# Pads' scatter ahead of the last group's rows, and a second layer norm in per-tile operations

## The edit

The pads' scatter is issued ahead of the last group's eight scatters. In the second norm of the token stages VectorE no longer writes the centred rows: it writes the negated mean (8 columns), ScalarE takes the squares of h2 with that as bias, and VectorE makes the normed rows from h2 in eight operations, one per tile, that add the negated mean and multiply by the reciprocal of the deviation. `h_back` gets a wait, so that h2 isn't overwritten before it is read.

```diff
-        ssum2 = sb("ssum2", [P, 3, TILES])
+        ssum2 = sb("ssum2", [P, 4, TILES])
...
                 pool.wait_ge(s_rows, ROWS * (g + 1))
                 pool.wait_ge(s_pos, POS * (g + 1))
+                if g == GROUPS - 1:
+                    pad_ends()
                 for t in range(TILES):
                     nc.gpsimd.indirect_dma_start(
                         slots, bass.IndirectOffsetOnAxis(posi[home(g)][:, t:t + 1], 0),
                         rows[home(g)][:, t, :], None).then_inc(s_sent[home(g)], 16)
-            pad_ends()
...
+            def minus_mean(g, sums, s_ln):
+                v.wait_ge(s_ln, LN * g + 1)
+                v.tensor_scalar(sums[:, 3, :], sums[:, 0, :], -1.0 / C, None, ALU.mult).then_inc(s_ln, 1)
+
...
             def center2(g):
-                center(g, xc2, ssum2, s_ln2)
+                if later(g):
+                    v.wait_ge(s_sq2, SQ * g)
+                minus_mean(g, ssum2, s_ln2)
...
-                scaled(g, xc2, hn2[:], ssum2, s_ln2, s_turn2)
+                v.wait_ge(s_ln2, LN * g + 3)
+                if later(g):
+                    v.wait_ge(s_turn2, g)
+                for t in range(TILES):
+                    m = v.tensor_scalar(hn2[:, t, :], h2[:, home(g)][:, t, :], ssum2[:, 3, t:t + 1],
+                                        ssum2[:, 2, t:t + 1], ALU.add, ALU.mult)
+                m.then_inc(s_ln2, 1)
...
+            def squares_around(g, sq_, sums, s_sq):
+                for t in range(TILES):
+                    act.activation(sq_[:, t, :], h2[:, home(g)][:, t, :], ACT.Square,
+                                   bias=sums[:, 3, t:t + 1], accum_out=sums[:, 1, t:t + 1]).then_inc(s_sq, 1)
+                act.wait_ge(s_sq, SQ * g + TILES)
...
-                squares(g, xc2, sq2, ssum2, s_sq2)
+                squares_around(g, sq2, ssum2, s_sq2)
...
                 act.wait_ge(s_htok, g + 1)
+                if g >= HOMES:
+                    act.wait_ge(s_ln2, LN * (g + 1 - HOMES))
```

## What the kernel has to compute

```python
def _layernorm(x, axis=-1, eps=1e-05):
    m = jnp.mean(x, axis=axis, keepdims=True)
    v = jnp.var(x, axis=axis, keepdims=True)
    return (x - m) / jnp.sqrt(v + eps)

h = tok(x)                                  # batch norm, depthwise 3x3 convolution, linear
h = concatenate([cls_tok, h], axis=1)
h = h + attn(_layernorm(h))                 # out = ((q k^T / 8) * M) v, M = 0.99 ** (i - j), causal
h = h + ffn(_layernorm(h))

# ffn, on xf = the normed rows:
logits = xf @ Wr + br
topk_logits, topk_idx = jax.lax.top_k(logits, 2)
gates = jax.nn.softmax(topk_logits, axis=1)
...
for e in range(64):
    y = jax.nn.relu(xf @ W1[e] + b1[e]) @ W2[e] + b2[e]
    out = out + combine[:, e:e + 1] * y
```

## The kernel as it stood

| | |
|---|---|
| median of 3 runs | 771.16 us (770.06 to 773.34) |
| profiled execution, its own time | 767.01 us |
| its span | 765.2 us |
| mean granted TensorE clock | 0.932 |
| PE busy | 626.4 us (82%) |
| DVE busy | 563.6 us (74%) |
| ACT busy | 464.7 us (61%) |
| POOL busy | 463.6 us (61%) |

### Its profile

The page is one execution under the profiler, slowest core; times in us unless marked ns, Lnnn a source line. Parts: engine busy times, 40 slices in busy tenths (PEclk is TensorE's granted clock), DMA queues, the critical chain, the costliest instruction groups (busy, mean ns, idle before and its releaser), DMA issues.

```text
span 765.2 us, 18341 instructions
## 1 busy us (share of the span) xinstructions
PE 626.4 (82%) x4942; PEld 422.0 (55%) x4942; DVE 563.6 (74%) x2451; ACT 464.7 (61%) x1591; POOL 463.6 (61%) x457
## 2 busy tenths in 40 slices
PE   2599889999999865729999989889999999888900
PEld 1244556656665554427677655555577777656600
DVE  5245899999999998856677778877298998767700
ACT  3568766666667653427899867767266666545300
POOL 0000355566648555666777777777377777777775
PEclk9889999999999987768999999999999999999965
DMA  8312299991000172042443233321422233223200
GB/s 286 95 30 48 54 241 160 176 163 43 23 18 20 45 322 46 26 110 69 98 93 81 73 77 76 80 51 24 117 69 77 73 80 80 68 77 81 68 16 1
DMA packets 85738, 65.67 MB, mean 86 GB/s; under 512 B 35280, under 2 KB 77038, under 8 KB 85341
## 3 DMA queue, kind: packets, MB, share of 16 engines
q1 hardware_dynamic: 70622, 45.78, 28.3%
q0 software_dynamic: 14464, 18.94, 8.6%
q10 hardware_dynamic: 576, 0.07, 0.1%
HBM read 30.33 MB, written 33.24 MB: 83 GB/s over the span
## 4 chain that ended last, share of the span: by engine, by line
PE 34%; POOL 15%; issue 12%; SPq 11%; DVE 10%; ACT 10%; DMA 6%; ACTq 1%; POOLq 0%; DVEq 0%
POOL out L626 13%; PE ps_conv L692 10%; SPq L536 9%; PE ps_turn L826 5%; PE ps_k L857 2%; PE ps_q L857 2%; PE ps_v L781 2%; PE ps_o L764 2%; PE ps_o L771 2%; ACT img L1672 2%; ACT img L1682 2%; PE ps_q L727 2%; DMA img<-img 2%; DVE ssum L1189 1%; DVE am L1244 1%
## 5 line engine op out<-in xcount | busy, mean ns | idle before, releaser
L602 POOL DMA_INDIRECT slot_rows<-rows,posi x128 | 143.5, 1121 | 138.3 <-DVE rows L1166 101.6
L626 POOL DMA_INDIRECT out<-img,ydst x160 | 156.5, 978 | 59.8 <-issue 46.3
L617 POOL DMA_INDIRECT second_rows<-img,ydst x160 | 156.9, 981 | 55.7 <-issue 44.2
L1498 DVE SCALAR_TENSOR_TENSOR img<-b2s,img 64x64 f32<-64x64 f32 (+1 forms) x544 | 148.6, 284 | 38.7 <-ACT img L1672 24.0
L826 PE MATMUL ps_turn<-kc 128*128 128x512 f32 x284 | 155.6, 644 | 0.0
L1712 ACT COPY work<-wall 128x192 f32 x216 | 58.5, 347 | 31.3 <-issue 21.9
L1597 ACT ACTIVATE norms<-norms 128x64 f32<-128x64 f32 x256 | 61.6, 243 | 18.6 <-DVE norms L1201 18.5
L1672 ACT ACTIVATE img<-img 128x64 f32<-128x64 f32 x160 | 56.8, 426 | 0.0
L826 PEld LDWEIGHTS ps_turn<-kc 128*128 128x128 f32 x284 | 46.9, 199 | 12.9 <-issue 11.7
L692 PE MATMUL ps_conv<-img,wtap 128*64 128x512 f32 x192 | 47.3, 645 | 4.2 <-DMA img<-img 4.2
L1682 ACT COPY img<-ps_conv 65x512 f32<-65x512 f32 x40 | 23.1, 578 | 41.3 <-PE ps_conv L839 41.3
(11 more groups left out here) (276 smaller groups left out, 1372.9 us busy)
## 6 DMA issues: line engine op xcount, KB each, us to landing
second_rows<-empty SPq DMA_DIRECT2D x1, 10800.0 KB, 84.3
img<-second_rows SPq DMA_DIRECT2D x40, 270.0 KB
wall<-experts SPq DMA_DIRECT2D x1, 6144.0 KB, 19.1
img<-slot_rows SPq DMA_DIRECT2D x96, 35.5 KB
second_rows<-img,ydst POOLq DMA_INDIRECT x160, 2.3
out<-img,ydst POOLq DMA_INDIRECT x160
img<-slot_rows SPq DMA_DIRECT2D x128, 17.8 KB
work<-x SPq DMA_DIRECT2D x4, 512.0 KB, 6.7
```

The costliest lines, as they stand in the source:

```text
L602: nc.gpsimd.indirect_dma_start(slots, bass.IndirectOffsetOnAxis(posi[home(g)][:, t:t + 1], 0), rows[home(g)][:, t, :], None).then_inc(s_se ...
L617: nc.gpsimd.indirect_dma_start(slots1, bass.IndirectOffsetOnAxis(ydst[r][:, k:k + 1], 0), xin[r][:, k, :], None, bounds_check=last_slot, o ...
L626: nc.gpsimd.indirect_dma_start(out_rows, bass.IndirectOffsetOnAxis(ydst[r][:, k:k + 1], 0), xin[r][:, k, ACC:ROW1], None, bounds_check=las ...
L1498: m = v.scalar_tensor_tensor(acc, b2s[half, bass.ds(e, C)], weight(block_)[half], acc, ALU.mult, ALU.add)
```

## On the chip

Slower: a run takes 2.3% more time than it did.

| | before | after |
|---|---|---|
| median | 772.04 us (4 runs, 770.06 to 773.34) | 788.25 us (4 runs, 787.46 to 792.0) |
| ratio | | 1.023, 95% interval 1.0202 to 1.0258 |
| profiled execution | 767.01 us, span 765.2 | 787.99 us, span 786.2 |
| pads' index begun | 317.0 | 343.0 |
| scatters of pass a, first and last issue | 330.5, 541.8 | 356.1, 561.0 |

The kernel is 2.3% slower: 18 us by the ratio, 16 by the medians. A ratio with its interval is an estimate from the runs, and not the quotient of the two medians; so both are given where they differ. One more run of the kernel before, at 772.92 us, joins the three told above.

What follows compares the result with a forecast made beforehand. The pads' scatter was taken to set the gap between token and expert stages, and mostly TensorE to carry the token stages' chain. Sum: 771.2 - 9.5 (pads) + 1.5 (norm) = 763 us, range 757 to 769.

Steps and rivals of the forecast that it cites:

- a gain of 8 to 10 us from the pads: Between token and expert stages: the pads' scatter issued earlier removes nearly all of a 10.2 us delay; 9.5 us in the sum.
- a loss of 1 to 2 us from the norm: Token stages, second norm: per-tile scaling in place of centring adds 0.1 us for each of 16 groups; 1.5 us in the sum.
- between 0 and 0.9 us more per group: VectorE in the token stages: the range of added time from dropping the centring and splitting the scaling into eight.
- 0.34 us of slack: VectorE's idle time before the sum of the first norm, where the chain touches it, taken to absorb added work.
- The low end: VectorE's scaling: eight per-tile operations priced like eight per-tile maxima, 1.10 us, so 0 us more per group.
- its squares 0.5 us sooner: ScalarE in the token stages: the squares begin 0.5 us earlier, which was said not to be on the chain.
- 10.2 us by which the pads land earlier: Pads' scatter moved ahead of the last group's eight: starts at about 318.7, lands near 328.0, nearly all of it gained.
- The idle time of ScalarE: Before the expert stages: ScalarE stands idle 10.01 us before staging unit 3, and would be free for it at 329.2.
- the length of the chain through the landing: From the scatter's issue at 328.95 through 9.24 us of DMA, SyncE's loads and a load, to TensorE at 342.85.
- a way to the other side: Token stages: scalings at 0.25 us each make VectorE the limit, 11 us added, 6 us gained: 776 us; slower given 0.07.

## Afterwards

### Why the prediction was wrong

The main cause: the new norm made a loop over VectorE, ScalarE and TensorE's attention longer than the one that had set the pace, which ran through TensorE's convolution. A group of the token stages took 16.96 us instead of 15.53. With the norm alone the kernel took 798.0 us against 772.9, ratio 1.028. Two parts make it up. Eight scalings of 128x64 hold VectorE for 1.79 us where one operation on 128x512 held it for 0.60; with one operation in their place the changed kernel took 774.9 us (ratio 1.0008 to before, against 1.023). And a square with a bias column takes ScalarE 0.34 us instead of 0.24; without that bias the changed kernel took 778.4 us (ratio 1.0087). With both costs taken out it took 763.4 us (ratio 0.9889), and its period was 15.53 us again, TensorE's.

The forecast was a gain of 8 to 10 us from the pads and a loss of 1 to 2 us from the norm, 763 us in all. The steps, one by one:

- The forecast gave VectorE between 0 and 0.9 us more per group, with 0.34 us of slack to absorb it, and took 0.1 us per group, 1 to 2 us in all, as the loss. This is the term that failed: the loss was 1.43 us per group, and 22 us (by the ratio) to 25 us (by the medians) with the norm alone. VectorE's own balance is 1.79 - 0.60 for the scaling and 0.53 less for the centring (0.61 to 0.08), +0.66 us: inside the range, but 0.32 us beyond the slack, and the rest of the 1.43 came by ScalarE, below. One lone tensor_scalar on 64 columns with a column operand had a duration of 0.25 us; eight of the new ones came at 0.22 each. The low end had been drawn from eight maxima at 1.10 us, an operation without column operands. The Trainium skill (VectorE: DVE Perf Modes, The TRN2 errata) says that a large tile pays the latency between instructions once and many small tiles pay it per tile. The trace is in line with that, with 0.60 us against 1.79 for the same elements; but the eight maxima, just as small, took 1.10, so part of the price may be the column operands, and no run here separates the two.

- The forecast had ScalarE begin its squares 0.5 us sooner, off the chain. Both halves are wrong, and without this step the loss could not be sized. The squares begin no sooner: in both kernels the first one starts 0.51 us after the start of the copy of the rows of the group before, right behind it. And they were 0.1 us from the chain: in the kernel before, the root ended at 201.93 and the reciprocal that needs it began at 202.03. The bias wasn't priced at all. Eight squares and the step to the root grew from 2.05 to 2.78 us, +0.73. The page of before had the price, in two lines:

```profile
L1597 ACT ACTIVATE norms<-norms 128x64 f32<-128x64 f32 x256 | 61.6, 243 | 18.6 <-DVE norms L1201 18.5
L1672 ACT ACTIVATE img<-img 128x64 f32<-128x64 f32 x160 | 56.8, 426 | 0.0
```

The second is the expert stages' residual, another function on the same shape with a scale column and a bias column; the first is the square with neither. The difference is 183 ns, an estimate of 90 ns for each column. The Trainium skill (ScalarE: Activation LUTs, What ACT_TABLE_LOAD costs) states about 93 ns for each pointer operand of an ACTIVATE. The trace agrees, with 335 against 242 ns.

- The sum that should have been made goes round the loop: squares, root, reciprocal, scaling, one-hots, the first norm's sum, and by attention to the squares of the next group. It gained 0.73 + 1.19 = 1.92 us. It had 0.34 us of slack ahead of the first norm's sum and 0.10 ahead of the reciprocal. That leaves 1.48, and 1.43 was measured. The 0.53 us saved on the centring lies on VectorE ahead of the wait for ScalarE, and only lengthened that wait, to 1.03 us. In the period the two costs don't add up: 0.72 us came back without the bias and 1.18 with the scaling in one operation, but only 1.43 with both, down to TensorE's loop. The times are too coarse to show this: 11 and 17 us came back alone, and 26 together, by the ratios.

- The token stages ended 26.0 us later in the profiled runs, where 15 periods of 1.43 make 21.5. Of the other 4.5 us, 2.6 lie in the first four periods, 72.9 us in place of 64.5. In 100 to 120 us the granted clock was 0.86 in the changed kernel and 1.00 before; whether that is their cause wasn't tried.

- Of the 10.2 us by which the pads land earlier, 8 to 10 were forecast as gain. That the move helps was right, the size wrong. With the move alone the kernel took 769.6 us against 772.9, ratio 0.9943, 4.4 us less (1.3 to 7.4). The pads did start right at their index (1.7 us after it was begun, against 12.0). But GpSimd issues 160 scatters in pass a, one each 1.27 us or so, some 203 us of the 211.3 that they took. It had rows and scatters to issue while ScalarE stood idle for 10 us, and itself waited only 6.2 us. That wait went in both kernels with the move, and the scatters of pass a took 204.9 us; with the norm changed and the pads in their old place they took 211.6. The idle time of ScalarE and the length of the chain through the landing had been read as the gain. That GpSimd's scatters set the pace of all that follows is argued, not shown: in 350 to 535 us of the kernel before, 36% of the chain is one line of SyncE's queue and 5% GpSimd's scatters (15% of it with the move alone), and the pause between the two passes varied from 12.3 to 17.6 us over all the profiles. Behind the new norm the medians put the move's worth at 10 us (798.0 to 788.3), the ratios at 4.

- The forecast named a way to the other side: each scaling at its full 0.25 us, VectorE as the limit, 0.7 us per group and 11 us in all, with 6 us gained from the pads, 776 us. It had the right stage and one of the two causes. It lacked the bias of the squares, and without the bias the kernel took 778.4 us; with it, 788.

### What to carry to other kernels

Before an operation is split by tiles, take the engine time of each small operation with the same operands (every per-partition column on ScalarE cost 0.09 us here, and each small VectorE operation 0.22 us), and follow it through each loop that the steady state has: slack is what each loop lacks to the longest, and not what is idle on one engine. Work removed ahead of a wait for another engine bought nothing here, and the longer work of that other engine landed on the loop nearly in full. Where a wait at a stage boundary is removed, look for the gain in the idle time of the engine with the most work behind it (GpSimd's 6.2 us), before that of the engine that visibly stands (ScalarE's 10).

### What the runs showed of the hardware

In the profile of the pads' move alone the token stages, which that edit leaves as they were, took 7.4 us longer (pads' index begun at 324.4 against 317.0). One stop of TensorE and what followed it is where. The matmuls, and then the windows (busy us of PE, PEld, DVE, ACT, POOL, with counts; then the granted clock, the DMA share and GB/s):

```profile
181.09 0.82 PE L782 MATMUL ps_v<-wq,work 128*128 128x128 f32 x5
185.24 1.01 PE L782 MATMUL ps_v<-wq,work 128*128 128x128 f32 x3 [3.33 <-issue]
```

```profile
180.00:186.00 6.00, 2.55 (x20) 1.95 (x17) 2.48 (x3) 1.78 (x3) 0.00 (x0) 0.83 1.20 136
186.00:190.00 4.00, 4.00 (x16) 2.44 (x16) 3.54 (x16) 2.00 (x6) 1.71 (x2) 0.50 0.88 113
```

TensorE stood for 3.33 us in the midst of a row of eight matmuls, for nothing that the profile shows, while the fill of `second_rows` was in flight (issued at 92.99, landed 99.5 us later; before, it took 84.3). The granted clock then fell to 0.50 (the 1.2 GHz level), and the convolution's 24 matmuls took 6.82 us instead of 5.37. This group took 21.60 us and the next 17.05, against 15.53, together 7.6 us more. That is more than the pads' move gained in this kernel. What the stop is, and how often runs without a profile have one, has not been tried.

A like stop may bear on the pads. In the changed kernel ScalarE stood 4.41 us ahead of staging the weights of unit 1 while the pads' scatter was in flight (issued at 344.75, landed 9.2 us later); before, it staged that unit with no pause, ahead of the scatter. With the move alone it stood 2.44 us, ahead of unit 2. It cost GpSimd nothing, which had the last group's rows to send.
